# The mixing stage's input projection and turning back, written for the two 64-row halves of TensorE

**Profiler page.** The page is one execution under the profiler, slowest core; times in us unless marked ns, Lnnn a source line. Parts: engine busy times, 40 slices in busy tenths (PEclk is TensorE's granted clock), DMA queues, the critical chain, the costliest instruction groups (busy, mean ns, idle before and its releaser), DMA issues. The chain is left out here.

```text
span 1328.6 us, 33041 instructions
## 1 busy us (share of the span) xinstructions
PE 1121.4 (84%) x11491; PEld 1063.3 (80%) x11491; DVE 761.6 (57%) x2354; ACT 672.7 (51%) x1523; POOL 372.4 (28%) x358
## 2 busy tenths in 40 slices
PE   1398995368379999999999679998399999999998
PEld 1398995235269899899898479998399999999998
DVE  3277977874652633634536437777455555555554
ACT  3265662246462423333233236665377777777775
POOL 6777200000200300301203004556322333333332
PEclk9698998676699999999999879998599999999999
DMA  8766511202610423334234488995211111111110
GB/s 208 179 94 140 133 38 41 55 0 81 268 29 1 102 69 96 79 88 98 61 101 94 123 247 276 295 297 164 75 46 52 51 45 49 53 50 50 50 51 20
DMA packets 166922, 134.51 MB, mean 101 GB/s; under 512 B 78101, under 2 KB 156044, under 8 KB 165488
## 3 DMA queue, kind: packets, MB, share of 16 engines
q1 hardware_dynamic: 152800, 112.22, 31.3%
q0 software_dynamic: 10384, 17.49, 4.3%
q10 hardware_dynamic: 3600, 3.01, 0.9%
HBM read 89.97 MB, written 43.53 MB: 100 GB/s over the span
## 5 line engine op out<-in xcount | busy, mean ns | idle before, releaser
L2227 PE MATMUL ph<-zt,wc 64*128 64x128 f32 x3204 | 198.1, 274 | 1.6 <-ACT ht L2128 1.1
L2219 PE MATMUL py<-w2c,ht 64*128 64x192 f32 x2136 | 195.8, 327 | 1.0 <-DVE yb L2169 1.0
L2227 PEld LDWEIGHTS ph<-zt,wc 64*128 64x128 f32 x3204 | 194.8, 190 | 2.0 <-ACT zt L2122 2.0
L1496 PE MATMUL pa<-wi,xn 96*85 96x96 f32 (+1 forms) x2048 | 185.5, 246 | 2.5 <-POOL mc L1348 2.5
L2107 POOL DMA_INDIRECT out_dram<-ob,xr x89 | 109.4, 1230 | 271.9 <-DVE ob L2173 267.8
L2128 ACT ACTIVATE ht<-ph,wc 128x128 f32<-128x128 f32 x534 | 157.9, 381 | 50.5 <-PE ph L2227 50.5
L1496 PEld LDWEIGHTS pa<-wi,xn 96*85 96x85 f32 (+1 forms) x2048 | 180.4, 155 | 3.4 <-POOL mc L1348 2.8
L2219 PEld LDWEIGHTS py<-w2c,ht 64*128 64x128 f32 x2136 | 174.8, 188 | 1.3 <-issue 1.3
L348 PE MATMUL ps_y<-wg,xt 128*112 128x192 f32 x672 | 126.4, 341 | 29.2 <-DVE yg L438 28.9
L1359 POOL TENSOR_TENSOR bd<-rr,mc 128x656 f32<-128x656 f32 x48 | 61.5, 1282 | 289.8 <-PE pb L1514 171.2
L1370 DVE COPY x<-pa 85x384 f32<-85x384 f32 x100 | 55.4, 554 | 145.2 <-PE pa L1496 145.2
(11 more groups left out here) (315 smaller groups left out, 1799.2 us busy)
## 6 DMA issues: line engine op xcount, KB each, us to landing
y<-yd SPq DMA_DIRECT2D x41, 384.0 KB, 5.2
gp<-kd SPq DMA_DIRECT2D x48, 246.0 KB, 2.8
xr<-xs SPq DMA_DIRECT2D x89, 98.0 KB, 1.9
yd<-yt SPq DMA_DIRECT2D x56, 144.0 KB, 1.9
hb<-h SPq DMA_DIRECT2D x41, 192.0 KB, 5.4
yd<-yt SPq DMA_DIRECT2D x40, 192.0 KB, 2.1
xg<-in_x SPq DMA_DIRECT2D x48, 112.0 KB
xg<-in_x SPq DMA_DIRECT2D x16, 294.0 KB
```

Of the source, the lines that this page charges most:

```text
L1496: mm = pe.matmul(p[:, i * EB:(i + 1) * EB], xn[0:rows, f, b, c * Q:c * Q + W], keep["wi"][0:rows, f, bass.ds(k * EB, EB)], start=(f == 0), ...
L2219: m = pe.matmul(py[h][:], ht[i % NB][r, k, :], w2c[i % 2][r, k, :], start=(k == 0), stop=(k == FC - 1))
L2227: return pe.matmul(ph[c % 4][:, c // 4, :], wc[i % NB][r, f:f + 128], zt[i % NB][r, part, :], start=start, stop=stop, skip_group_check=True)
```

**Starting point.**

| | before |
|---|---|
| median of 3 runs | 1328.32 us (1326.09 to 1331.13) |
| the profiled execution | 1330.29 us, span 1328.6 us |
| PE busy | 1121.4 us (84% of the span), 11491 matmul instructions |
| weight loads (PEld) busy | 1063.3 us (80%) |
| DVE, ACT, POOL busy | 761.6, 672.7, 372.4 us |
| mean granted TensorE clock | 0.928 of full speed |

**Task.**

```python
def _L0_attn_ref(x, gamma, W_in, b_in, conv_w, A, Bp, C, W_out, b_out):
    residual = x
    rms = jnp.linalg.norm(x, axis=-1, keepdims=True) * x.shape[-1] ** (-0.5)
    xn = gamma * (x / (rms + EPS))
    xp = xn @ W_in.T + b_in                       # 192 -> 384
    xpad = jnp.pad(xp, ((0, 0), (3, 0), (0, 0)))
    xc = jnp.zeros_like(xp)
    for k in range(4):
        xc = xc + xpad[:, k:k + L_, :] * conv_w[:, k]
    sigA, sigB, sigC = jax.nn.sigmoid(A), jax.nn.sigmoid(Bp), jax.nn.sigmoid(C)
    def step(h, xt):
        h = sigA * h + sigB * xt[:, :, None]
        y = jnp.einsum('ben,en->be', h, sigC)
        return (h, y)
    _, ys = jax.lax.scan(step, h0, jnp.swapaxes(xc, 0, 1))
    out = jnp.swapaxes(ys, 0, 1) @ W_out.T + b_out
    return out + residual
...
h = h + _L0_attn_ref(_layernorm(h, axis=-1), ...)
```

**Modification.** The turned input becomes xc: even batch rows lie on 64 partitions and odd ones on the other 64, with the 192 features in three slices of 64. A product covers 64 rows of the array, and the two halves work on the two rows of a pair, each into its own bank; a chunk takes three products, accumulated. The weights are needed on both halves, so wx holds a copy of two slices with the halves exchanged. The row of ones is gone: the scaled features of a token sum to zero, so the last feature is replaced by 1, its weights are subtracted from the others, and its place holds the bias; POOL prepares this in the text stage. In the normalising stage a turned tile is evicted by six copies instead of two. Turning back also works on halves, eight or seven tokens a unit, evicted by both engines at once, with three staging buffers of eight tokens instead of four of four. All of the stage is written out with counts for its waits that are worked out ahead; an extra order of X, R (the last two groups' carried states) and T is made by section().

```diff
-            pool.wait_ge(iot, 4)
+            pool.wait_ge(iot, IOTA)
+            pool.wait_ge(p_in, 80)
+            pool.tensor_tensor(win_row[:], win_row[:], gam[:, :].unsqueeze(1).to_broadcast([128, KO, D]), ALU.mult
+                               ).then_inc(iot, 1)
+            pool.wait_ge(iot, IOTA + 1)
+            pool.tensor_tensor(win_row[:, :, 0:D - 1], win_row[:, :, 0:D - 1],
+                               win_row[:, :, D - 1:D].to_broadcast([128, KO, D - 1]), ALU.subtract).then_inc(iot, 1)
+            pool.wait_ge(iot, IOTA + 2)
+            pool.tensor_copy(win_row[:, :, D - 1], bcol[:, :]).then_inc(iot, 1)
+            pool.wait_ge(iot, FIXED)
...
-                act.activation(wi[0:HD, k, :], ph[k][0:HD, 0:E], ACT.Identity, scale=gam[:, k:k + 1]).then_inc(p_taken, 1)
+                if k == 0:
+                    act.activation(wi[:, 0, :], ph[0][:, 0:E], ACT.Copy).then_inc(p_taken, 1)
+                else:
+                    act.activation(wi[0:KR, 1, :], ph[1][0:KR, 0:E], ACT.Copy)
+                    act.activation(wi[KR:128, 1, :], ph[1][0:KR, 0:E], ACT.Copy).then_inc(p_taken, 1)
...
-            pe.wait_ge(p_in, 80)
+            pe.wait_ge(iot, FIXED)
             for k in range(2):
-                for m in range(3):
-                    t = pe.transpose(ph[k][0:HD, m * 128:(m + 1) * 128], win_row[:, m, k * HD:(k + 1) * HD], ident[:])
+                for m in range(KO):
+                    t = pe.transpose(ph[k][0:KT - k * KR, m * 128:(m + 1) * 128], halves(win_row[:, m, :], k), ident[:])
...
+def halves(row, f):
+
+    return row[:, 0:KT] if f == 0 else row[:, KT:D]
...
-        pz = [[[bank(nc, ctx, f"pz{j}{k}{f}", [HD, 4, CB]) for f in range(2)] for k in range(2)] for j in range(2)]
+        pz = [[[bank(nc, ctx, f"pz{j}{k}{f}", [128, 4, CB]) for f in range(2)] for k in range(2)] for j in range(2)]
...
-        def columns(m, j, f):
+        def columns(m, j, f, h):
             t = first_token(m, j)
-            return xn[0:HD, f, :, HALO:HALO + LP].rearrange("p b (c t) -> p b c t", c=NCHUNK)[:, :, :, t:t + count(m, j)]
-
-        def turned_tokens(m, j, f):
-            return pz[j][m % 2][f][:, 0:count(m, j), :].rearrange("p i (b c) -> p b c i", c=NCHUNK)
+            x = xc[h * KR:(h + 1) * KR, f, :, HALO:HALO + LP]
+            return x.rearrange("p b (c t) -> p b c t", c=NCHUNK)[:, :, :, t:t + count(m, j)]
+
+        def turned_tokens(m, j, f, h):
+            p = pz[j][m % 2][f // 2][(f % 2) * KR:(f % 2) * KR + KR, 0:count(m, j), :]
+            return p.rearrange(
+                "p i (b h c) -> p h b c i", h=2, c=NCHUNK)[:, h]
...
-            pool.memset(xn[0:HD, :, :, 0:HALO], 0.0).then_inc(ones, 1)
-            pool.wait_ge(ones, 1)
-            pool.memset(xn[HD:HD + 1, 1, :, HALO:], 1.0).then_inc(ones, 1)
-            pool.memset(xn[HD:HD + 1, 1, :, 0:HALO], 0.0).then_inc(ones, 1)
-            pool.wait_ge(ones, 3)
+            for j in range(2):
+                for k in range(2):
+                    pool.memset(z[j][k][:, :, D - 1], 1.0).then_inc(ones, 1)
+            for f in range(3):
+                pool.memset(xc[:, f, :, 0:HALO], 0.0).then_inc(ones, 1)
+            pool.wait_ge(ones, 7)
+            pool.tensor_copy(wx[0:KR, :], keep["wi"][KR:KT, 0, :]).then_inc(ones, 1)
+            pool.wait_ge(ones, 8)
+            pool.tensor_copy(wx[KR:KT, :], keep["wi"][0:KR, 0, :]).then_inc(ones, 1)
+            pool.wait_ge(ones, 9)
...
-                for f in range(2):
-                    act.wait_ge(turned[0], 2 * m + f + 1)
-                    act.activation(columns(m, 0, f), turned_tokens(m, 0, f), ACT.Copy).then_inc(taken[0], 1)
+                for f in range(3):
+                    if f != 1:
+                        act.wait_ge(turned[0], 2 * m + f // 2 + 1)
+                    for h in range(2):
+                        c = act.activation(columns(m, 0, f, h), turned_tokens(m, 0, f, h), ACT.Copy)
+                    if f:
+                        c.then_inc(taken[0], 1)
 
             def make(m):
                 for i in range(count(m, 0)):
                     t = first_token(m, 0) + i
-                    c = act.activation(z[0][m % 2][:, i, :], h[:, t, 0:D], ACT.Identity, scale=zs[:, t:t + 1],
+                    c = act.activation(z[0][m % 2][:, i, 0:D - 1], h[:, t, 0:D - 1], ACT.Identity, scale=zs[:, t:t + 1],
                                        bias=nz[:, t:t + 1])
...
-                        t = pe.transpose(pz[j][m % 2][f][:, i, :], z[j][m % 2][:, i, f * HD:(f + 1) * HD], keep["ident"][:])
+                        t = pe.transpose(pz[j][m % 2][f][0:KT - f * KR, i, :], halves(z[j][m % 2][:, i, :], f), keep["ident"][:])
...
-XU = CB // 4
 IU = EB // 4
-TU = [4] * 10 + [3] * 14
-UNITS = XU + IU + len(TU)
-XHEAD = 8
-NYT = 4
-
-
-def unit_order(last):
-
-    order = [("I", n) for n in range(IU)]
-    if last:
-        return order + [("T", n) for n in range(len(TU))]
-    order += [("X", n) for n in range(XHEAD)]
-    for n in range(len(TU)):
-        order += [("T", n), ("X", XHEAD + n)]
-    assert len(order) == UNITS and XHEAD + len(TU) == XU
-    return order
-
-
-def mix(nc, io, dr, keep, xn):
+NPAIR = B // 2
+TU = [8] * 5 + [7] * 6
+REACH_STEP, TURN_STEP = 2, 5
+NYT = 3
+
+
+def section(k):
+
+    out = []
+    if k >= 0:
+        out += [("I", n) for n in range(IU)]
+    for step in range(NPAIR):
+        if k + 1 < NBLK:
+            out += [("X", step)]
+        if k >= 0 and step == REACH_STEP:
+            out += [("R",)]
+        if k >= 0 and 0 <= step - TURN_STEP < len(TU):
+            out += [("T", step - TURN_STEP)]
+    return out
...
+def evictions():
+
+    count, out = 0, {}
+    for k in range(-1, NBLK):
+        for e in section(k):
+            if e[0] == "I" and e[1] % 2 == 0:
+                count += 1
+                out[k, "I", e[1]] = out[k, "I", e[1] + 1] = count
+            elif e[0] in ("X", "T"):
+                count += 1
+                out[k, e[0], e[1]] = count
+    return out
...
+def completions():
+
+    count, out = 0, {}
+    for k in range(-1, NBLK):
+        for e in section(k):
+            if e[0] == "I":
+                count += 1
+                out[k, "I", e[1]] = count
+            elif e[0] in ("X", "T"):
+                count += 2
+                out[k, e[0], e[1]] = count
+    return out
...
-        yt = [sb(f"yt{j}", [EB, 4, CB]) for j in range(NYT)]
-        pa = [bank(nc, ctx, f"pa{j}", [128, 4, 128]) for j in range(4)]
-        pst = bank(nc, ctx, "pst", [128, B, NCHUNK])
-        pb = [bank(nc, ctx, f"pb{j}", [128, 4, Q]) for j in range(2)]
+        yt = [sb(f"yt{j}", [EB, TU[0], CB]) for j in range(NYT)]
+        pa = [bank(nc, ctx, f"pa{j}", [128, 512]) for j in range(6)]
+        pb = [bank(nc, ctx, f"pb{j}", [128, 512]) for j in range(2)]
+        pst = pa[4][:, 0:CB].rearrange("s (b c) -> s b c", c=NCHUNK)
...
+        def turn_banks(k, n):
+            if k + 1 < NBLK or n % 3 == 0:
+                return pb
+            return pa[0:2] if n % 3 == 1 else pa[2:4]
...
+                p = turn_banks(k, n)[who]
+                if m >= NYT:
+                    eng.wait_ge(stored[m % NYT], 16 * (m // NYT))
+                copy(yt[m % NYT][:, 0:TU[n], who * KR:(who + 1) * KR],
+                     p[0:EB, 0:TU[n] * KR].rearrange("e (t c) -> e t c", c=KR)).then_inc(free[who], 1)
...
-            def input_unit(k, before, m, n):
-                p = bank(before, m)[0:W, :, :].rearrange("w a b -> w (a b)")
-                for i in range(4):
-                    b, c = divmod(4 * n + i, NCHUNK)
-                    for f in range(2):
-                        rows = HD + f
-                        mm = pe.matmul(p[:, i * EB:(i + 1) * EB], xn[0:rows, f, b, c * Q:c * Q + W],
-                                       keep["wi"][0:rows, f, bass.ds(k * EB, EB)],
-                                       start=(f == 0), stop=(f == 1))
-                mm.then_inc(unit, 1)
+            def product(h, f, k, m, c):
+                r = slice(h * KR, (h + 1) * KR)
+                w = wi[r, 1, :] if f == 2 else wi[r, 0, :] if f == h else wx[r, :]
+                return pe.matmul(pa[2 * (m % 3) + h][0:W, c * EB:(c + 1) * EB], xc[r, f, m, c * Q:c * Q + W],
+                                 w[:, k * EB:(k + 1) * EB], start=(f == 0), stop=(f == 2))
+
+            def input_pair(k, m):
+                for who in range(2):
+                    if m >= 3:
+                        pe.wait_ge(free[who], EVICTED[k - 1, "X", m - 3])
+                    elif k:
+                        pe.wait_ge(free[who], EVICTED[k - 1, "I", IU - 1])
+                if k and m == 2:
+                    pe.wait_ge(h_ok, k * NG)
+                for c in range(NCHUNK):
+                    for f in range(3):
+                        last = [product(h, f, k, m, c) for h in range(2)]
+                for mm in last:
+                    mm.then_inc(unit, 1)
...
+            def turn_back(k, n):
```

(248 more changed lines are left out.)

35 lines of the change are left out of this document (19 added, 16 removed).

**Effect.** Change in run time: -3.2%.

The kernel after takes 1286.8 us (median of 4 runs, 1285.18 to 1288.91) against 1329.72 us before (median of 4 runs; the first three gave the 1328.32 us shown above): a ratio of 0.968 (95% interval 0.965 to 0.971), 42.9 us less. The forecast was 1279 us, with a range of 1262 to 1303.

What follows compares the result with a forecast made beforehand. TensorE was taken to bound the kernel where the change acts, with ACT and DVE following. The terms summed as 1328 - 43 - 14 - 4 + 10 + 2 = 1279 us, range 1262 to 1303.

Steps and rivals of the forecast that it cites:

- Projection: Mixing stage's input projection: 3072 half products at 46.4 ns take 142 us instead of 185.5, 43 us less, all on the path.
- Fear of a floor: Input projection: if a half's instruction cannot beat 61.8 ns, it takes 190 us, kernel about 1326; outcome "same" given 0.04.
- Turning back: Turning y back in mixing: 150 ns a token falls to some 93 on two halves, 14 us less over 246 tokens.
- Larger stores in the last block: Last block of mixing, where stores set the pace (24 over 18.00 us): larger ones give some 4 us less.
- Waiting at the block borders: Borders between mixing blocks: waiting there for all evictions may cost 2 us more.
- Normalising: Normalising stage, paced by ACT: six evictions of 256 instead of two of 512, 0.9 us more in 11 steps, 10 us.

**Why the prediction came out as it did.**

The main cause of the gain is that TensorE works on two batch rows side by side, one on each half of the array: the input projection of a pair of rows takes 1.98 us in 24 half products instead of 2.67 us in 16 whole ones, 44 us less over 64 pairs. That it is the side by side, and not the shorter product, was shown by issuing all products of one half before those of the other, with nothing else changed: within a half an instruction then came every 83 ns, as it does on the whole array, instead of every 41; a pair took 3.45 us at full clock (6.60 in the first block, where half the clock was granted), and the kernel 1436.5 instead of 1286.8 us. That order also puts neighbours into the same bank of PSUM; whole-array products of the kernel before that alternate between two banks gain nothing by it (0.99 ns a moving column against 0.94). With the old projection put back into the otherwise new mixing stage, the kernel took 1318.3 us.

- **Projection: 43 us less forecast, 44 measured.** The mechanism was right, and so was taking it from another stage that already ran two halves. The near agreement of the sizes is luck: an instruction was put at 90.6 ns before and 46 after, both from busy times, where the distance between units says 83.5 and 41. Over all instructions both are some 15 us too much, which cancels in the difference.
- **Fear of a floor: not borne out.** The strongest way to no gain was that an instruction on a half could not cost less than the 62 ns seen elsewhere. One every 41 ns in the trace settles it.
- **Turning back: 14 us less forecast, 13 measured.** The way there was wrong in two places that cancelled: the cost before was read as 150 ns a token, from the busy time of a group that overlaps its neighbours, where the distance between units says 110; and two halves were put at 93 ns, where 58 were measured. The 13 us are also not a size of turning back alone: put back to the whole array, it lengthened mixing by 22 us beside the new projection, and by 7 beside the old one.
- **Larger stores in the last block: 4 us less forecast, 2.6 measured. Waiting at the block borders: 2 us more forecast, none seen.** From the first store to the next stage it took 17.8 us instead of 20.4. The stores do set the pace there: the evictions waited for them 15.1 us before and 16.5 after, ACT and DVE together. The larger stores alone were not tried apart from the new order and banks. TensorE's idle time before a block's first convolution was 0.8 us before and 0.3 to 0.7 after.
- **Normalising: 10 us more forecast, 14.0 measured.** This is the term that was mis-sized. Evicting a turned tile pair in six copies of 64 partitions x 256 elements instead of two of 96 x 512 was put at 0.9 us more a step, on the view that a copy of 256 takes 0.39 us and that neighbours overlap in part. Six took 2.53 us, 0.42 each with no overlap to speak of, against 1.20 for two: 1.33 us more in each of ten and a half steps, 14 us. With the old normalising put back the stage took 47.4 instead of 61.4 us. That ACT sets the pace there is read from the trace, where six copies (2.53 us) and four scalings (1.86 us), overlapping slightly, fill a step of 4.32 us; relieving ACT was not tried.
- **Writing the stage out, and the new order of units.** Alone they are worth under 1%: with the old projection, old normalising and old turning in the new order the kernel took 1323.0 us, a ratio to before of 0.993 (0.991 to 0.995). The forecast had only the stores for this, 4 us.
- **What stays open.** In the two traces the stages that the change leaves alone take 6 us longer after. Over the six kernels traced the routing stage alone varies from 181 to 187 us without following the edits, so no cause in the change is claimed. With the four microseconds of normalising, less the 2.5 by which mixing came out better than forecast, it makes up the distance from 1279 to 1286.8 us.

The Trainium skill's page "TensorE: Matmul & The Clock Gate", in its part on packing small matmuls, says that products on different row groups of the array run at the same time. The traces agree: an instruction every 41 ns in alternation, every 83 ns between neighbours on the same half.

**What to carry to other kernels.**

A contraction of 192 fits an array of 128 rows badly as two products of 96; as three of 64 on two halves it cost three quarters here (1.98 against 2.67 us a pair), with two independent rows of work, each with banks of its own, that alternate product by product. Count what the new layout asks of the stage that produces it: 14 of the 61 us won in the mixing stage were paid back there, in more and smaller evictions. And if the work that is mixed in between is left on the whole array, nearly half of the 43 us won is lost again (1307 instead of 1287 us), so change neighbours together; read a unit's price from the distance between units, not from the busy time of its group.

**What the runs showed of the hardware that was not expected.**

- Changing between products on halves and on the whole array has a price of its own. In four kernels, which combine the old and the new projection with the old and the new way of turning back, a step of one pair of rows and eight tokens cost 0.3 us more whenever the two kinds differed (1.18 instead of 0.88 us for whole-array tokens, 0.74 instead of 0.47 for half ones), with two changes a step. The Trainium skill's page "TensorEngine Tiling (Array Packing)", under Key Properties, says that changing the tiling mode drains TensorE; the sign agrees, and the runs add the size, about 0.15 us a change if both cost the same (an estimate from these 0.3 us). That it is a drain, and not for instance the weight loads that find no room beside the product ahead, was not told apart.
- With the two halves of the projection run one after the other, TensorE was granted half its clock for 114 us on end although it was busy for 112 of them; it rose to full only after whole-array products had begun. With the same products alternating, the clock was 0.50 in the first 5.2 us of the stage and 0.91 in the next five; with the old whole-array products, 0.77 and 0.90. So the first projection took 6.60 us a pair at half clock, and later stretches of the same kernel, at a granted 1.00, 3.45 us.
